# One-hot halves on ScalarE, and bias, zeroing and destination loads in other places, in the prologue of a four-layer graph network

**Profiler page.** The page is one execution under the profiler, slowest core; times in us unless marked ns, Lnnn a source line. Parts: engine busy times, 40 slices in busy tenths (PEclk is TensorE's granted clock), DMA queues, the critical chain, the costliest instruction groups (busy, mean ns, idle before and its releaser), DMA issues.

```text
span 3209.7 us, 48246 instructions
## 1 busy us (share of the span) xinstructions
PE 2858.9 (89%) x15034; PEld 1892.2 (59%) x15034; DVE 1866.8 (58%) x5317; ACT 1257.0 (39%) x3665; POOL 1017.9 (32%) x1048
## 2 busy tenths in 40 slices
PE   1789885999999989897788999799999999999998
PEld 1544444999899888887144444455555555545446
DVE  6578884888878766667235433355555555513334
ACT  1122225787778777774004000144444444401000
POOL 3065567777777777776000000000000000000000
PEclk6599986999999999996968999899999999999999
DMA  8966654333333333321843333300000000132232
GB/s 237 402 187 183 194 173 112 101 91 89 89 86 88 89 86 87 88 55 34 299 146 118 102 102 100 106 7 3 7 5 5 7 3 7 38 102 70 83 102 78
DMA packets 245030, 317.60 MB, mean 99 GB/s; under 512 B 121467, under 2 KB 162084, under 8 KB 240740
## 3 DMA queue, kind: packets, MB, share of 16 engines
q1 hardware_dynamic: 191412, 179.07, 19.7%
q0 software_dynamic: 49104, 104.11, 10.9%
q10 hardware_dynamic: 4320, 31.95, 2.5%
HBM read 237.42 MB, written 77.59 MB: 98 GB/s over the span
## 4 chain that ended last, share of the span: by engine, by line
PE 49%; DVE 23%; issue 9%; ACT 5%; POOL 5%; DMA 5%; DVEq 4%; SPq 0%; POOLq 0%
PE PS L1153 17%; PE PS L998 15%; DVE SUMS L1567 4%; DMA BG<-a_d 3%; PE PS L822 3%; PE PS L939 3%; POOL BG L532 3%; PE PS L964 3%; PE PS L977 3%; POOL a_d L523 2%; ACT BG L653 2%; DVE BG L1703 2%; DVEq L1582 2%; DVE OHB L1430 2%; DVE X L1573 1%
## 5 line engine op out<-in xcount | busy, mean ns | idle before, releaser
L523 POOL DMA_INDIRECT a_d<-VAL,IDXS x499 | 492.4, 987 | 241.4 <-issue 135.9
L1153 PE MATMUL PS<-BG,SL 128*128 128x512 f32 (+1 forms) x1440 | 534.7, 527 | 12.2 <-ACT SL L736 12.2
L532 POOL DMA_INDIRECT BG<-feat_d,IDXST x500 | 490.4, 981 | 152.5 <-issue 127.2
L653 ACT ACTIVATE BG<-BG,SL 128x64 f32<-128x64 f32 x2000 | 513.5, 337 | 0.0
L1567 DVE TENSOR_TENSOR SUMS<-SUMS,PS 128x640 f32 x500 | 409.0, 818 | 165.6 <-PE PS L939 153.4
L1153 PEld LDWEIGHTS PS<-BG,SL 128*128 128x128 f32 x1440 | 273.9, 193 | 250.6 <-issue 222.4
L564 POOL MEMSET BG<- 128x7680 f32 x1 | 6.5, 6499 | 1297.1 <-DVE MV L1834 1297.1
L939 PE MATMUL PS<-OHB,BG 128*128 128x128 f32 x2000 | 339.2, 293 | 0.0
L977 PE MATMUL PS<-OHB,X 128*128 128x128 f32 x2000 | 319.5, 283 | 1.7 <-DVEq L1545 1.7
L977 PEld LDWEIGHTS PS<-OHB,X 128*128 128x128 f32 x2000 | 289.7, 197 | 14.7 <-issue 1.7
L964 PE MATMUL PS<-W1A,X 65*128 65x256 f32 x1000 | 276.0, 399 | 3.9 <-ACT X L627 0.9
(11 more groups left out here) (298 smaller groups left out, 4084.2 us busy)
## 6 DMA issues: line engine op xcount, KB each, us to landing
BG<-a_d SPq DMA_DIRECT2D x171, 256.0 KB, 4.2
AL<-a_d SPq DMA_DIRECT2D x137, 256.0 KB, 2.6
a_d<-BG POOLq DMA_DIRECT2D x30, 1088.0 KB, 40.4
feat_d<-SUMS ACTq DMA_DIRECT2D x30, 1040.0 KB, 5.0
BG<-rel_d SPq DMA_DIRECT2D x100, 160.0 KB
X<-in_edge_attr_dram SPq DMA_DIRECT2D x124, 128.0 KB
SUMS<-a_d SPq DMA_DIRECT2D x52, 256.0 KB, 2.6
SL<-key_d SPq DMA_DIRECT2D x50, 256.0 KB
```

The source lines that it names most:

```text
L523: pool.indirect_dma_start(a_d.rearrange("n (w o) -> (n w) o", o=1), bass.IndirectOffsetOnAxis(ap=IDXS[:, t:t + 1], axis=0), VAL[:, t:t + 1 ...
L532: pool.indirect_dma_start(RING[:, t // NB % 3, t % NB, :], None, feat_d.rearrange("n (r d) -> (n r) d", r=R), bass.IndirectOffsetOnAxis(ap ...
L653: last = act.activation(m, m, ACT.Copy, scale=EXT[:, b % 2, k, 1 + q:2 + q])
L1153: last = pe.matmul(PS[:, to + q, 0:width], lhs[:, i, c, :], w[:, c, q * width:(q + 1) * width], start=(c == 0), stop=(c == kc - 1))
```

**Timings so far.**

| What | Before |
|---|---|
| time, median of 3 runs | 3207.38 us (3206.33 to 3209.21) |
| profiled execution, its own time | 3211.49 us |
| span of the profiled execution | 3209.7 us |
| busy share TensorE / VectorE / ScalarE / GpSimd | 89% / 58% / 39% / 32% |
| prologue, to the first gather of the attention sum | about 482 us |
| stretch 62 to 100 us: DMA share, TensorE clock | 1.02, 0.50 |
| stretch 250 to 300 us: TensorE busy, VectorE busy | 46.57 us, 40.37 us of 50 |
| stretch 250 to 300 us: ScalarE busy, DMA share | 12.49 us of 50, 0.62 |

**Reference program.**

```python
h = jnp.maximum(_layernorm(x, axis=-1), 0.0)
feat_all = jnp.einsum('ni,rhid->rnhd', h, conv_weights)         # 8 relations, 4 heads of 64
el = jnp.sum(feat_all[edge_type, edge_src] * attn_l[edge_type], axis=-1)
er = jnp.sum(feat_all[edge_type, edge_dst] * attn_r[edge_type], axis=-1)
e = leaky_relu(el + er)                                          # softmax over the edges of each dst
...
x = x + (h_out + h_bias)
```

**Modification.** ScalarE makes the high halves of the one-hots, as relu(1 - |index - row|), in two activations for each half, two halves ahead of TensorE's use. VectorE makes only the low halves. GpSimd adds `h_bias` to x, which VectorE did ahead of the loop. GpSimd starts the 30 zeroing DMAs as soon as its row of zeros is made, where it waited for the norm's scale. The loads of the destination rows `D80` go behind the weights and the stores of `rel_d` and `key_d`.

```diff
@@ SyncE
-            for h in range(H):
-                ...
-                load(D80[h * NB:(h + 1) * NB, 0:NS - 1, :], dst[...], "dst_in")
-                ...
             load(X[:, 0:NT - 1, :], x[...], "x_in")
             ...
             load(key_d..., KEYT..., "key_out")
+            for h in range(H):
+                ...                                        # the same loads of D80
             sp.wait_ge(s("n0_tp"), NT)
             load(HB, row(h_bias, P), "hb_in")
@@ in the loop of the rows
                         sp.wait_ge(s("oht_ready"), 2 * u + h + 1)
+                        sp.wait_ge(s("oht_high"), 2 * u + h + 1)
@@ GpSimd
-            step(pool.memset(ZRO, 0.0))
+            pool.memset(ZRO, 0.0).then_inc(s("zero_ready"), 1)
             pool.iota(TCOL, ...).then_inc(s("zero_ready"), 1)
-            pool.wait_ge(s("norm_scale"), 1)
+            pool.wait_ge(s("zero_ready"), 1)
             for t in range(NT):
                 pool.dma_start(rows(a_d, t)..., bc(ZRO.unsqueeze(1), [P, 2, AD // 2])).then_inc(s("a_zero"), 16)
...
+            pool.wait_ge(s("hb_in"), 16)
+            pool.tensor_tensor(X[:, :, :], X[:, :, :], bc(HB.unsqueeze(1), [P, NT, D]), ALU.add).then_inc(s("x_biased"), 1)
             pool.wait_ge(s("x_biased"), 1)
@@ ScalarE
+            def high_one_hot(u, h):
+                b, v = u % 2, u // 2
+                act.wait_ge(s(f"rows{b}_in{h}"), 16 * (1 + h) * (v + 1))
+                if u >= 1:
+                    act.wait_ge(s("er_ps"), 2 * (u - 1) + h + 1)
+                step(act.activation(OHT[:, h, 1, :], RB[b][:, h, :], ACT.Abs, bias=IOTP[:, 1:2], scale=-1.0))
+                act.activation(OHT[:, h, 1, :], OHT[:, h, 1, :], ACT.Relu, bias=1.0, scale=-1.0).then_inc(s("oht_high"), 1)
+            act.sem_inc(s("oht_high"), 4)
+            for h in range(2):
+                high_one_hot(0, h)
+            highs = 2
...
                     act.activation(STAGE[...], PS[:, 4 + q, :]..., ACT.Copy).then_inc(s("tab_free"), 1)
+                    if highs < 2 * IT and halves_before(4 * t + q + 1) > highs - 2:
+                        high_one_hot(highs // 2, highs % 2)
+                        highs += 1
@@ TensorE
                 pe.wait_ge(s("oht_ready"), 2 * u + h + 5)
+                pe.wait_ge(s("oht_high"), 2 * u + h + 5)
@@ VectorE
-                ts(OHT[:, h, 0, :], RB[b][:, h, :], IOTP[:, 0:1], None, ALU.is_equal)
-                mine(dve, ts(OHT[:, h, 1, :], RB[b][:, h, :], IOTP[:, 1:2], None, ALU.is_equal), "oht_ready", 2 * u + h + 5)
+                mine(dve, ts(OHT[:, h, 0, :], RB[b][:, h, :], IOTP[:, 0:1], None, ALU.is_equal), "oht_ready", 2 * u + h + 5)
...
-            dve.wait_ge(s("n0_tp"), NT)
-            dve.wait_ge(s("hb_in"), 16)
-            tt(X[:, :, :], X[:, :, :], bc(HB.unsqueeze(1), [P, NT, D]), ALU.add).then_inc(s("x_biased"), 1)
```

More of the change, by code:

```diff
@@ L322, in counted_at, with halves_before @@
             return c if new and c < T else None
+        def halves_before(n):
+            return min(2 * IT, (n - 1) * 2 * IT // (4 * NT) + 1) if n else 0
         def ring(t):
@@ L384, in _ @@
             load(key_d.rearrange("(b t e) -> t b e", b=LB, e=P), KEYT.rearrange("t (b e) -> t b e", b=LB), "key_out")
+            for h in range(H):
+                nb = (NS - 1) * NB
+                k = EFULL - nb
+                load(D80[h * NB:(h + 1) * NB, 0:NS - 1, :], dst[0:nb * P].rearrange("(b t e) -> t b e", b=NS - 1, e=P), "dst_in")
+                load(D80[h * NB:h * NB + k, NS - 1, :], dst[nb * P:EFULL * P].rearrange("(t e) -> t e", e=P), "dst_in")
+                load(D80[h * NB + k:h * NB + k + 1, NS - 1, 0:ETAIL], dst[EFULL * P:E].rearrange("(o e) -> o e", o=1),
+                     "dst_in")
             sp.wait_ge(s("n0_tp"), NT)
@@ L603, in _ @@
                 act.dma_start(rows(feat_d, t), STAGE[:, i, :, :].rearrange("p r n -> p (r n)")).then_inc(s(f"stage_out{i}"), 16)
+            assert highs == 2 * IT
             for i in range(2):
@@ L890, in _ @@
                 table_part(n // 4, n % 4)
-                if halves * 4 * NT <= n * 2 * IT:
+                if halves < halves_before(n + 1):
                     u, h = halves // 2, halves % 2
@@ L1394, in _ @@
             step(stt(out=KEY0, in0=IDXS[:, :], scalar=4096.0, in1=DREL[:, 0:T], op0=ALU.mult, op1=ALU.add))
-            dve.wait_ge(s("zero_ready"), 1)
+            dve.wait_ge(s("zero_ready"), 2)
             dve.wait_ge(s("pe_mark"), PE_MARKS["base_ps"])
```

**Estimate beforehand.** It took VectorE to bound the loop, TensorE next, and a chain through x and the weights before it. A 58 us delay less 45 us of gains gave 13 us slower: 3220 us, range 3178 to 3242 us.

**Effect.** New time over old: 1.009, so slower.

The changed kernel takes 3236.1 us, median of four runs (3228.71 to 3253.06), against 3207.84 us for the kernel before (3206.33 to 3209.21). The ratio is 1.009, with a 95% interval of 1.0052 to 1.0127: it is slower by 28 us.

The account below looks back on a forecast made before the run.

Parts of the forecast that it names:

- The load delay: Prologue: early zeroing packets alternate with those of x and the weights, so the weights' products start 58 us later.
- The other way that it weighed: Prologue: SyncE's queue gets half the engines' time, delay 18 us, time 3180 us; any faster outcome had chance 0.30.
- What the delay starts from: Prologue: the weights' products start at 54.95 us, taken as when x and the weights are in.
- The loop: Loop: 100 high halves off VectorE save 30 us, counted as 25 us because TensorE becomes the next limit.
- The early stalls: Loop start: with zeroing over before the loop, first row loads and TensorE's early stalls give 12 us back.
- The bias: Ahead of the loop: moving the bias addition to GpSimd takes 8.2 us off VectorE.
- a sum of 13 us: Whole kernel: 58 us of delay less 45 us of gains makes it 13 us slower.

**Why the prediction was right in the outcome, and where its terms were not.**

**The main cause.** The zeroing of the count matrix, 30 large DMAs, started at 4 us instead of 55 us and ran against the loads of x and the weights. With only the zeroing put back behind the norm, the changed kernel went from 3236.1 to 3194.7 us; with only the early zeroing, the kernel before went from 3207.4 to 3266.8 us. The first product of the weights, which the whole prologue hangs on, started at 114.56 us in place of 54.95.

**The load delay was sized right.** The prediction took one packet of each queue in turn, 171 ns for a zeroing packet and 55 ns for one of x, and came to loads in at about 113 us and a delay of 58 us. Measured: the first product at 114.56 us, a delay of 59.6 us, with 2113 packets of zeroing to 2077 of loads between 54 and 80 us. The other way that it weighed, half of the engines' time for SyncE's queue and 3180 us, did not come: the loads got 20 to 23% from 31 to 80 us. Between 20 and 31 us they had only 262 packets to 1045, which one for one does not describe; why is open. The Trainium skill, "DMA: Bandwidth & Descriptors", section "Queues, rings and completion order", says that each DMA engine goes round robin between the queues that have work, a packet at a time. By the packet counts from 31 us on the trace agrees.

**What the delay starts from was read wrongly.** The prediction took 54.95 us as the time at which x and the weights are in. In the kernel before, the last load that the products need was issued at 43.20 us and took 8.8 us to land, so it was in at 52.0 us, while VectorE worked almost without a pause (0.44 us) up to the products (start us, us, what):

```profile
42.00 9.91 DVE XST L1327 x30
51.94 2.10 DVE MV L1333 x30
54.95 2.29 DVE BG L1356
```

Where the loads alone came earlier (zeroing behind the norm, destination rows behind the weights, bias on VectorE), the last of them was in at 39.2 us and the products still started at 54.66 us. So VectorE's own work set this start, with the loads 3 us ahead of its end; the loads slipped by some 62 us and the path by 59.6 us.

**The loop was sized right.** The prediction gave 25 us for taking 100 one-hot halves off VectorE, less than their 30 us since TensorE is the next limit. With the zeroing and the bias in their old places and the one-hots on ScalarE, the way from the first load of rows to the first gather shrank by 25.7 us (355.2 to 329.5) and the kernel by 22 us, to 3185.4. The destination rows were loaded later in it too; that the gain is that of the one-hots rests on the step of the loop, 6.0 us in place of 6.55 us long after these loads.

**The early stalls were oversized.** It gave 12 us for row loads and early stalls without the zeroing beside them. With the bias on VectorE in both, early zeroing shortened the same way by 8.7 us (329.5 to 320.8), and in the kernel before, alone, by 7.1 us. How much of this is loads and how much the clock is not separated: in the fourth and fifth 10 us of this way TensorE's clock was 1.00 with the early zeroing and 0.83 without.

**The bias was the step that failed.** "The bias takes 8.2 us off VectorE" was true of VectorE's own instruction, but the addition takes 16.34 us on GpSimd, and a cast of VectorE that starts beside it takes 15.7 us instead of 0.66. With the bias back on VectorE, the stretch between the last turned tile and the first load of rows went from 30.5 to 15.5 us, and the first gather came 6.2 us earlier. So this part costs 6 us where a gain of 8.2 was counted. Where the zeroing was behind the norm, having the bias on GpSimd made the kernel 9 us slower (3194.7 against 3185.4), of which the two traces show 2.4 us at the first gather (454.93 against 452.49); the rest is open. The Trainium skill, "SBUF — State Buffer", section "SBUF: two separate sides", says that a VectorE instruction in a two-port mode and a GpSimd instruction contend for a shared pair of SBUF ports, which is an exclusive lock: whichever starts first has it for the whole instruction, and the other blocks. The trace agrees: with the zeroing behind the norm, the cast that began after the addition ended 0.5 us after it, and a cast needs 0.66 us alone.

**A gain was not foreseen.** From the first product of the weights to the last turned node tile it was 52.6 us before and 38.8 us after, because the clock was 0.50 for the whole of the turning before and rose to 1.00 after some 4 us in the changed kernel. That is 13.8 us, and it hid most of the step that failed: the bias came out 14.4 us worse than counted (8.2 and 6.2). That a sum of 13 us came within 5 us of the traces is partly luck, as these two misses cancelled. The gain is seen in all three traces with early zeroing (38.8, 38.8 and 38.7 us).

**The sum.** At the first gather: +59.6 us (loads), -13.8 (clock), +14.6 (the cast, between the turned tiles and the row loads), -42.6 from there (25.7 one-hots, 8.7 stalls, 8.2 bias): +17.8 us. The two profiled executions differ by 17.2 us.

**Left open.** The median is 28 us up and the two traces differ by 17 us. Timed runs of the kernels with early zeroing spread widely (3228.71 to 3253.06 us here, 3253.64 to 3271.38 us with the early zeroing alone), and their profiled executions were among the fastest. The slower ones had the lower mean granted clock of TensorE: 0.937, 0.934, 0.932 and 0.927 in the runs of the changed kernel at 3228.71, 3235.6, 3236.59 and 3253.06 us, and 0.936 in the fastest against 0.928 to 0.929 in the other three with the early zeroing alone. So TensorE's clock was low for longer in them. In which stage, and whether they had the 13.8 us at all, is not known, as no slower one was traced.

**What to carry to other kernels.**

Bulk DMA work that nobody needs soon is not free when it is started early: it takes its turns against the first loads, and here small packets (55 ns) beside large ones (171 ns) got less than a quarter of the engines' time. Start it when the last load that the critical chain needs is in, and early enough for its own reader: held back by another 50 us it made the first scatter wait until 232 us (148.6 us without), and the one run took 3219.5 us where 3185.4 us was the median without. And before a long elementwise instruction goes to GpSimd, look for VectorE casts that will run beside it: an addition of 16.34 us there made a cast of 0.66 us take 15.7 us.

**What the runs showed of the hardware that was not expected.**

- TensorE can be fully busy at the low clock for long: from 79 to 107 us without a pause at a granted clock of 0.50 (1.2 GHz), with the DMA engines at 1.02 (the kernel before) and just as well at 0.01 (the zeroing held back until the node tiles were turned). In the changed kernel the clock rose to 1.00 (2.4 GHz) some 4 us after the start of the same work. TensorE had stood still for 47.88 us ahead of it in the first two and for 80.15 us in the changed kernel. The Trainium skill, "TensorE: Matmul & The Clock Gate", section "What's actually happening", says that the throttled state is the default and that activity releases it. The trace of the changed kernel agrees, the other two do not; the measurement decides, and the reason is not known.
- The order of start matters for the blocked cast. A cast that was over before the addition began took 0.66 us; the one that began 0.08 us after it took 16.77 us.
